# Two attentions and two feed-forward networks on one core: value products of two key chunks issued together

**Profiler page.** One profiled execution on the slowest core, in us unless ns is written; L12 is line 12 of the kernel. 1 busy time (PEld: TensorE's weight loads), 2 busy tenths in 40 slices (PEclk: granted clock), 3 DMA queues, 4 the chain that ended last, 5 costly groups with the idle time before them and its releaser, 6 DMA issues. The chain is left out here.

```text
span 2675.2 us, 38778 instructions
## 1 busy us (share of the span) xinstructions
PE 2402.8 (90%) x11670; PEld 998.4 (37%) x11670; DVE 2007.5 (75%) x3309; ACT 1158.8 (43%) x1312; POOL 627.4 (23%) x296
## 2 busy tenths in 40 slices
PE   7998999999999999999989973999998999998906
PEld 4454333333333333333347651333333333345405
DVE  5635788888888888888854665888887888854593
ACT  1122444444444444444431210566665666622551
POOL 0001344444444444444421212000000000050240
PEclk9988999999999999999999995899999999998958
DMA  5423202020202020200010005303104000010000
GB/s 171 163 80 72 52 0 55 0 54 0 54 0 54 0 54 0 54 0 0 0 36 1 12 24 90 49 0 39 16 0 56 0 1 1 0 36 0 0 0 32
DMA packets 58237, 84.21 MB, mean 31 GB/s; under 512 B 7396, under 2 KB 41042, under 8 KB 58164
## 3 DMA queue, kind: packets, MB, share of 16 engines
q1 hardware_dynamic: 52778, 76.44, 12.1%
q10 hardware_dynamic: 5386, 6.78, 1.5%
HBM read 46.52 MB, written 24.10 MB: 26 GB/s over the span
## 5 line engine op out<-in xcount | busy, mean ns | idle before, releaser
L979 DVE TENSOR_REDUCE a_peaks<-ps 128x1 f32<-128x401 f32 x2144 | 1130.4, 569 | 236.4 <-PE ps L860 210.3
L1066 ACT ACTIVATE a_probs<-ps 128x1024 f32<-128x1024 f32 (+1 forms) x834 | 831.4, 1022 | 677.4 <-PE ps L886 657.7
L886 PE MATMUL ps<-a_qst,a_kst 128*128 (+5 forms) x2502 | 766.0, 381 | 10.7 <-ACT a_probs L1066 9.9
L860 PE MATMUL ps<-a_kst,a_qst 128*128 128x401 bf16 (+1 forms) x2144 | 687.4, 346 | 47.4 <-DMA a_kst<-keys 21.8
L899 PE MATMUL ps<-a_probs,a_vst 128*64 128x512 f32 (+2 forms) x3328 | 664.2, 611 | 0.0
L779 POOL TENSOR_TENSOR a_sums<-a_sums,a_probs 128x1024 f32<-128x1024 f32 (+1 forms) x160 | 389.6, 2435 | 410.7 <-ACT a_probs L1066 410.7
L860 PEld LDWEIGHTS ps<-a_kst,a_qst 128*128 (+3 forms) x2144 | 197.5, 98 | 708.0 <-DVE a_peaks L979 375.8
L886 PEld LDWEIGHTS ps<-a_qst,a_kst 128*128 128x128 bf16 (+3 forms) x2502 | 243.8, 99 | 208.0 <-issue 31.3
L899 PEld LDWEIGHTS ps<-a_probs,a_vst 128*64 128x64 f32 (+2 forms) x3328 | 117.9, 121 | 219.3 <-issue 208.6
L810 POOL TENSOR_TENSOR attn<-a_outs,a_spread_sums 128x512 f32 x16 | 20.2, 1264 | 681.1 <-ACT a_spread_sums L1076 681.1
L779 DVE TENSOR_TENSOR a_sums<-a_sums,a_probs 128x1024 f32<-128x1024 f32 x128 | 155.7, 1217 | 2.9 <-ACT a_probs L1066 0.9
(11 more groups left out here) (246 smaller groups left out, 1939.1 us busy)
## 6 DMA issues: line engine op xcount, KB each, us to landing
a_qst<-qs_attn SPq DMA_DIRECT2D x44, 256.0 KB
a_kst<-keys SPq DMA_DIRECT2D x48, 200.1 KB
a_vst<-values SPq DMA_DIRECT2D x12, 768.0 KB
keys<-ks SPq DMA_DIRECT2D x8, 800.5 KB, 3.7
values<-vs SPq DMA_DIRECT2D x12, 512.0 KB, 2.7
a_kst<-keys ACTq DMA_DIRECT2D x24, 200.1 KB, 5.6
a_qst<-queries SPq DMA_DIRECT2D x18, 256.0 KB
values<-vc SPq DMA_DIRECT2D x12, 256.0 KB, 2.0
```

Of the source, the lines that this page charges most:

```text
L860: nc.tensor.matmul(ps[:, bank, 0:PIECE], qst[0:p1_rows, par, j, 0, bass.ds(b * BLK + t * P, P)], kst[0:p1_rows, par, j, 0, at:at + PIECE], ...
L886: ins = nc.tensor.matmul(ps[0:k, S_BANKS + 2 * (st % 2) + q, :], kst[0:rows, par, j, stack, c * P:c * P + k], qst[0:rows, par, j, stack, b ...
L979: nc.vector.tensor_reduce(peaks[:, j * TPB + t, quarter:quarter + 1], ps[:, bank, 0:PIECE], AX.X, ALU.max).then_inc(look_reduced, 1)
L1066: nc.scalar.activation(probs[0:k, st % ring], ps[0:k, S_BANKS + 2 * (st % 2):S_BANKS + 2 * (st % 2) + 2, :], ACT.Exp, scale=scale).then_in ...
```

**Timings so far.**

| | before |
|---|---|
| time, median of three | 2680.59 us |
| span of the profiled execution | 2675.2 us |
| TensorE matmul busy | 2402.8 us (90%) |
| VectorE busy | 2007.5 us (75%) |
| ScalarE busy | 1158.8 us (43%) |
| GpSimd busy | 627.4 us (23%) |
| window 797 to 831 us (34.00 us, first attention): TensorE, VectorE busy | 32.53, 30.00 us |
| window 1800 to 1840 us (40.00 us, second attention): TensorE, VectorE busy | 39.45, 33.84 us |
| value products (line 899): busy, mean of one, number | 664.2 us, 611 ns, 3328 |
| VectorE's maxima of looks (line 979): busy, mean of one, number | 1130.4 us, 569 ns, 2144 |
| TensorE idle ahead of the spread of the sums (line 915), ended by VectorE's sum | 37.9 us |

**Reference program.**

```python
x = x + L0_xattn(layernorm(x), ctx)   # 16 heads of 64, LoRA, 4 extra context rows attended apart
x = x + L0_ffn(layernorm(x))
x = x + L1_xattn(layernorm(x), ctx)   # 16 heads of 16, then a small network
x = x + L1_ffn(layernorm(x))          # quantised, with scales over whole tensors

# inside both attentions, per head
s = einsum('bhid,bhjd->bhij', q, k) * scale
o = einsum('bhij,bhjd->bhid', softmax(s, axis=-1), v)
```

**Modification.** In the loop of a block, the products of an even chunk are no longer issued at the step at which its probabilities are first taken up, but at the next chunk's, right ahead of that chunk's own. The last chunk, number 12, stays alone after the loop.

```diff
                     for k in places.get((st, 2), []):
                         item(k, next_par, next_b, n + 1)
-                    if meets:
+                    if meets and c % 2:
+                        values(c - 1, par, n)
                         values(c, par, n)
                 values(KCH - 1, par, n)
```

**Estimate beforehand.** The prediction took TensorE as the limit, busy nearly all the time, with VectorE close behind at 88% and 85%. Its sum was 2680.6 - 32 (first attention) + 24 (second attention) = 2672 us, range 2638 to 2706.

**Outcome.** The edit cost 2.9% of the run time.

The changed kernel took 2755.57 us (median of four runs, 2753.83 to 2757.94) against 2677.59 us for the kernel before in the same rounds: a ratio of 1.0293, 95% interval 1.0276 to 1.0310, which is 78.0 us slower. The span of the profiled execution went from 2675.2 to 2751.7 us.

The account below looks back on a forecast made before the run.

Parts of the forecast that it names:

- Joining the products of two chunks: Value products on TensorE: joining saves 0.15 us, entering 0.09 more, so 0.24 us a join; six joins, 1.44 us a block.
- The first attention keeps 1.0 us a block: First attention, 32 blocks: of 1.44 us saved a block, about 1.0 us stays, 32 us in all.
- rival case: Both attentions: looks starve and fill; first keeps only 0.2 us a block, second loses 0.4 a pair; 2712 us.
- The later products of chunks 8 and 10 use up the wait at the end of the block: First attention, block end set by VectorE's reciprocal and joined sum: later products fill TensorE's wait, leaving about 1.0 us a block.
- In the second attention VectorE starves for 1.0 us a pair: Second attention, 16 blocks: VectorE idles 1.0 us; two chunks take 6.2 to 6.3 us, 0.25 more; six pairs lose 24 us.
- The exponentials still find their slots free: Probability rings: they hold both chunks, so dependences forbid nothing and exponentials find free slots; no time was charged.
- The strongest way to the other side: The rival case: first attention's looks, among VectorE's 1.2 us additions, also starve and fill; 2680.6 - 6 + 38 = 2712 us.

**Why the prediction was wrong.**

It forecast 2672 us, no change to speak of, with 2638 to 2706 as the range; 2755.57 us was measured, 78.0 us slower than the kernel before. The main cause: with two chunks' value products in one run, TensorE brings VectorE no look for about 1.9 us and then brings the looks of two chunks in one bunch, faster than VectorE can take their maxima; looks have three PSUM banks, so TensorE must wait. With the maxima cut to half of the columns in both kernels, the same change went from 78.0 us slower to 7.8 us faster, and TensorE's wait for them in the changed kernel fell from 68.7 to 15.8 us.

Point by point:

- *Joining the products of two chunks saves 0.24 us, 1.44 us a block in the first attention.* Right as a saving: eight products in a row take 1.87 us up to the next look, and the value products' busy time fell from 664.2 to 601.2 us.
- *The first attention keeps 1.0 us a block, 32 us.* This is the step that failed: it lost 1.1 us a block (34.2 to 35.3), 34 us in all, which makes 66 of the 84 us by which the forecast missed. The sum put the waits for VectorE's maxima at nothing in this attention and left them to its rival case. But VectorE's additions of the probabilities, 1.2 us each, fall among the looks, and some pairs carry seven looks: 54.2 us of new waits for VectorE's maxima, up to 0.84 us at once. That is 1.7 us a block; further short waits count as busy and were not added up. With the looks moved between the two products, which gives most joins up but leaves the products nearly as late, these waits were gone and the first attention came back to 34.05 us a block. The additions' share was read from the timeline and not tested by itself.
- *The later products of chunks 8 and 10 use up the wait at the end of the block.* Right: the wait for VectorE's sum fell from 37.9 to 1.3 us and the wait for the last exponential rose from 9.9 to 44.8. It is an exchange and hardly a loss: with the products of chunks 10 and 11 put back to their old steps in the first attention, the kernel still took 2751.18 us.
- *In the second attention VectorE starves for 1.0 us a pair, and two chunks take 0.25 us longer, 24 us in all.* The mechanism was right and the size was half of what came: 6.45 us a pair over five pairs of one block instead of the 6.2 to 6.3 forecast, 2.9 us a block (40.6 to 43.4), 45 us in all with the one long block. What the estimate left out: the looks don't come evenly, so VectorE sometimes starves 1.2 or 1.6 us and not 1.0; the turn of the shifts then waits for the last maximum (14.1 us in all there); and ScalarE's exponentials bunch too, up to four nearly back to back, which costs about 0.5 us a block: with short maxima the changed kernel's block was 0.6 us longer than that of the kernel before, with exponentials over half of the queries as well only 0.1.
- *The exponentials still find their slots free.* They waited 86.0 us for value products, 12.1 before, which the prediction missed; 73.0 us of it lie in the first attention, 13.0 in the second. With short maxima they waited 86.0 us as well, and the first attention was 0.5 us a block faster than without the change.
- *The strongest way to the other side* named the cause (looks that starve and fill in both attentions) and gave 2712 us for it, with 0.2 us a block still kept in the first attention. This case came, 44 us stronger than that, since the first attention lost; the stated range ended at 2706, short even of this rival's 2712.

The long block halfway through the second attention grew by 5.2 us, 2.3 more than its neighbours. TensorE stands idle at its start (3.3 us before, 1.9 after, ahead of a look), and soon after it went idle its granted clock fell from 1.00 to 0.50 of full speed (1.2 GHz), and once more some microseconds later: the mean over the block is 0.90 before (51.22 us) and 0.85 after (56.39 us), and it is 1.00 in every other block there. By these means some 10 us of the block ran at the lower level before and some 17 after, an estimate by which the slower clock cost some 3 us more; no run tested it by itself.

What stays open: why the clock stayed down longer there, how much of the joins' 63 us a kernel with looks placed anew around the pairs would keep, and what a fourth bank for looks would give; none of it was tried.

**What to carry to other kernels.**

When two engines run at 85% or more of the same stretch and hand tiles over through a few buffers, ask of a reordering how long the second engine now gets nothing, and how many tiles come in one bunch; an average of busy time answers neither. The first engine's saving counts only if the buffers span the longest gap: here three looks of 0.5 us covered a gap of 1.0 us with room to spare, and not one of 1.9 us followed by a bunch of nine. Cheapening the second engine's operation in both kernels tells such a loss from one by late data.

**What the runs showed of the hardware.**

VectorE waited for GpSimd. VectorE's multiply and addition and GpSimd's addition at the end of a block, before and then after (timelines of both engines; each has two inputs in SBUF):

```profile
819.41 2.35 POOL L779 TENSOR_TENSOR a_sums<-a_sums,a_probs 61x1024 f32<-61x1024 f32 x1 [2.36 <-ACT a_probs L1066]
...
819.61 2.69 DVE L998 TENSOR_TENSOR qs_attn<-qs_attn,a_recip 128x512 f32 x1
...
822.23 1.21 DVE L779 TENSOR_TENSOR a_sums<-a_sums,a_probs 128x1024 f32<-128x1024 f32 x1
```

```profile
834.62 0.69 DVE L999 TENSOR_TENSOR qs_attn<-qs_attn,a_recip 128x512 f32 x1
...
835.09 2.44 POOL L779 TENSOR_TENSOR a_sums<-a_sums,a_probs 61x1024 f32<-61x1024 f32 x1 [2.10 <-ACT a_probs L1067]
835.23 3.38 DVE L779 TENSOR_TENSOR a_sums<-a_sums,a_probs 128x1024 f32<-128x1024 f32 x1
```

Whichever of VectorE's two operations starts behind GpSimd's waits for it: the multiply took 2.69 us before and 0.69 after, the addition 1.21 and 3.38, and it ended 1.08 us after GpSimd's (837.53 to 838.61), about its own time alone. The Trainium skill, SBUF — State Buffer, section "SBUF: two separate sides", says that the two share a pair of ports as an exclusive lock for the whole instruction; this trace agrees. Here it made no difference in time: the two operations together took 3.90 us before and 4.07 after, although the mean of VectorE's additions rose from 1217 to 1748 ns and might have been taken for the cause. With the looks moved between the two products it was 1745 ns too, and the first attention was as fast as before.
